# Gapless x and result, x transposed on TensorE alone, a padded router, and W2's second half and b2 issued later

## The chip, the cores and the metric

One core of one Trainium2 chip runs the whole program. The metric is the device time of one execution in microseconds, from three timed runs of the kernel before; one more execution was profiled.

## The reference, cut to what matters

x has 4 sequences of 512 tokens with 128 features. The block is a macaron: a feed-forward layer, an attention-like layer, the same feed-forward layer again, each on a layer-normalised input and each added back to x.

```python
x = x + 0.5 * ffn(layernorm(x))        # top-1 of 8 experts
x = x + attn(layernorm(x))             # exponential moving average instead of softmax attention
x = x + 0.5 * ffn(layernorm(x))
# ffn: logits = xn @ w_router; sel = argmax; wgt = softmax(logits)[sel]
#      out = wgt * (relu(xn @ w1[sel] + b1[sel]) @ w2[sel] + b2[sel])
```

All data are float32. The change touches how x comes in, the router's logits for the first feed-forward layer, the loads of the second weight matrices, and how the result goes out.

## The kernel before, in words

The five engines' programs are written out by hand, with semaphores between them; nothing is planned by a tool. The 2048 tokens are 16 tiles of 128, in 4 groups (g) of 4 tiles. The first feed-forward layer sends each token to one expert: tokens are sorted by expert into 23 tiles of 128 slots, gathered from DRAM in that order, run through their expert's weights, stored, and gathered back.

**Up to the first gather.** SP issues, in this order, the constants, x in three loads (groups 0, 1, and 2 with 3; line 240), the transposed second half of x, prepared by the host (XT, line 260), HALF, all of W1, all of W2 and b2. The tile X has 136 columns a token tile, 128 of x and 8 for later logits, so x lands in pieces of 512 bytes with gaps. TensorE runs five filler matmuls (`keep_warm`, line 466: 128x512 in f16 on zeros) while it waits for the constants, centres the router (line 649), runs two more fillers, transposes groups 0 and 1 (line 470), which ScalarE copies to XT (line 355), and takes the logits of all four groups: 16 matmuls of 128 tokens by 8 experts (`route`, line 480). A float32 matmul runs as two passes, so 16 matmuls stand in the trace as 32. Then six fillers run.

VectorE takes the layer norm's sums of groups 0 to 2 meanwhile (line 728). GpSimd makes the reciprocal roots (lines 291 and 293), ScalarE normalises a group (line 384) and issues its store to DRAM (line 346). When the logits are there, VectorE picks each token's expert (`choose`, lines 746 to 751), sums along the tiles (line 764), takes the last group's sums, and turns ranks into slots (lines 777 to 801). TensorE makes ranks (lines 487 to 489), runs 28 fillers, and makes the table of which row goes to which slot (line 496). VectorE casts it to row_of_slot (line 822), which releases GpSimd.

**The first gather.** `gather(0)` waits for row_of_slot and for all four stores of normalised rows, and then issues 23 indirect loads, one after the other (line 306). Tile j is transposed (line 505), multiplied by W1 (line 513), passed through relu (line 393), multiplied by W2 (line 523) and given b2 (line 850). TensorE waits for W2 before its first use, VectorE for b2.

The attention layer and the second feed-forward layer follow. The last combination (line 875, or lines 909 and 890 for the last three tiles) writes the result into X, and SP and ScalarE store it in six pieces, the last two of one tile each (line 253).

Of the kernel before, what the change touches and what calls it, by code (L numbers as in the profile page):

```python
# [55 lines left out]
def program(nc, x, xt, w1, b2, w2, attn, const, half, out):  # L56
    with ExitStack() as ctx:
# [20 lines left out]
        X = sb("X", [P, NT, HX])  # L78
        XN = sb("XN", [P, NT, H])
# [21 lines left out]
        router = sb("router", [P, E])  # L101
# [81 lines left out]
        def first_bank(g):  # L183
            return (psT, psH[0])[g]
# [12 lines left out]
        x_in, xt_in = sems("x_in", 3), sem("xt_in")  # L197
# [39 lines left out]
        def _(sp):  # L237
            def load_x(g0, g1, sem_):
                c = slice(g0 * TG, g1 * TG)
                sp.dma_start(X[:, c, 0:H], x_rows[:, c, :]).then_inc(sem_, 16)  # L240

# [101 lines left out]
        def _(act):  # L343
# [5 lines left out]
            def store_out(t0, t1):  # L349
                act.wait_ge(add_sb, t1)  # L350
                act.dma_start(out_rows[:, t0:t1, :], X[:, t0:t1, 0:H]).then_inc(out_st, 16)
# [28 lines left out]
            def normalise(n, g, part=range(TG)):  # L380
                act.wait_ge(rstd_sb[n], g + 1)
                for i in part:
                    t = g * TG + i
                    last = nc.scalar.activation(XN[:, t, :], X[:, t, 0:H], ACT.Identity, scale=rstd[:, t:t + 1],  # L384
                                                bias=nmr[:, t:t + 1])
                if part[-1] == TG - 1:
                    last.then_inc(xn1_sb if n == 1 else xn_sb[n // 2], 1)
# [21 lines left out]
            for g in range(2):  # L409
                evacuate(0, g, first_bank(g))  # L410
# [52 lines left out]
        def _(pe):  # L463
# [89 lines left out]
            def tile(k, j):  # L553
# [4 lines left out]
                if k == 0 and j == 0:  # L558
                    pe.wait_ge(w2_in, 16)
# [34 lines left out]
            def route_part(b):  # L594
# [7 lines left out]
                for i in range(TG):  # L602
                    last = nc.tensor.matmul(r_bank(b)[:, S_R + i * E:S_R + (i + 1) * E], XT[:, b, i * P:(i + 1) * P],
                                            router[:, :], start=True, stop=True)
# [42 lines left out]
            keep_warm(5, psV)  # L647
# [14 lines left out]
            for j in range(NJ):  # L662
                tile(0, j)
                if j == 4:
                    pe.wait_ge(aw_in, 16)
                    nc.tensor.matmul(psQ[:, 0:E], AW[:, A_OT:A_OT + H], router[:, :],
# [40 lines left out]
        def _(dve):  # L707
# [18 lines left out]
            def ln_sums(g):  # L726
                for i in range(TG):
                    last = v.bn_stats(bns[:, i, :], X[:, g * TG + i, 0:H])  # L728
                return mark(last)

            def ln_stats(n, g):
                dve.wait_ge(order, ln_sums(g))
# [140 lines left out]
            def combine(k, t):  # L873
                dve.wait_ge(yg_in[t], 16 * (k + 1))
                return v.scalar_tensor_tensor(X[:, t, 0:H], yg[:, t, :], half_w[:, t:t + 1], X[:, t, 0:H],  # L875
# [9 lines left out]
            def combine_out(t):  # L885
                if t < T_DIRECT:
                    combine(1, t).then_inc(add_sb, 1)
                else:
                    dve.wait_ge(yg_in[t], 32)
                    v.scalar_tensor_tensor(X[:, t, 0:H], yg[:, t, :], far_w[:, t - T_DIRECT:t - T_DIRECT + 1],  # L890
# [75 lines left out]
            def row_sums(b):  # L966
                dve.wait_ge(x2_sb, b + 1)
                dve.wait_ge(s_free, b + 1)
                return ln_sums(b)

            v.memset(idle[:, :], 0.0).then_inc(idle_sb, 1)  # L971
            v.memset(hot[:, :, 0:1], 0.0)
# [3 lines left out]
            v.tensor_copy(router[:, :], psG[:, 0:E]).then_inc(rw_sb, 1)  # L976
# [138 lines left out]
```

## Time and profile before

| what | value |
|---|---|
| median of three runs | 180.75 us (179.83 to 181.57) |
| the profiled execution, own time | 179.34 us |
| its span, first to last instruction | 177.5 us |
| PE busy | 162.8 us (92%) |
| VectorE, ScalarE, GpSimd busy | 111.8, 88.9, 97.5 us |
| chain that ended last | PE 50%, POOL 15%, DMA 14%, issue 8%, DVE 7%, ACT 3% |

PE is TensorE, PEld its weight loads, DVE VectorE, ACT ScalarE, POOL GpSimd, SP the queue that issues most transfers. Times in rows count from the span's start. A busy share says how long an engine had an instruction in it, not that the instruction was needed: fillers count too. The chain is followed back from the last instruction, at each step to what released it.

### The profile page before, as it was taken

The numbers are of one execution on the slowest core, as the hardware profiler recorded it, in microseconds if no ns is written. First come the engines' busy times: TensorE is split into PE (matmuls) and PEld (weight loads), VectorE is DVE, ScalarE is ACT, GpSimd is POOL, SyncE is SP. The second block draws the span as 40 slices with busy tenths as digits, with TensorE's granted clock in tenths as the row PEclk, the third lists the DMA queues.
The fourth block names the chain that finished last, engine by engine and source line by source line (L and its number), as shares of the span: only waits on it lengthen the run. The fifth ranks groups of instructions, "written<-read, shape, count | busy, mean of one in ns | idle before, by whom it ended". The sixth has DMA issues, their size and how long they took to land.

```text
span 177.5 us, 4062 instructions
## 1 busy us (share of the span) xinstructions
PE 162.8 (92%) x1175; PEld 134.5 (76%) x1175; DVE 111.8 (63%) x433; ACT 88.9 (50%) x274; POOL 97.5 (55%) x117
## 2 busy tenths in 40 slices
PE   7899996999999699999999998997999999999920
PEld 2795453999999699956867784454999999999920
DVE  1747974445655387678798998984456655456460
ACT  3381341656656455962625454850655655665500
POOL 5340227777777746784334060517777777756640
PEclk9999999999999999999999999999999999999995
DMA  4999951223369421220000011031233369533481
GB/s 98 324 395 399 402 197 44 72 78 96 84 62 74 124 76 46 82 71 15 15 0 4 0 59 61 6 118 44 63 85 82 99 62 70 117 85 81 116 166 55
DMA packets 16900, 18.32 MB, mean 103 GB/s; under 512 B 2320, under 2 KB 12176, under 8 KB 16880
## 3 DMA queue, kind: packets, MB, share of 16 engines
q1 hardware_dynamic: 12608, 11.05, 18.8%
q0 software_dynamic: 2496, 5.12, 17.8%
q10 hardware_dynamic: 1776, 1.90, 3.0%
q8 instruction: 11, 0.18, 0.4%
q14 instruction: 9, 0.07, 0.1%
HBM read 12.09 MB, written 5.96 MB: 102 GB/s over the span
## 4 chain that ended last, share of the span: by engine, by line
PE 50%; POOL 15%; DMA 14%; issue 8%; DVE 7%; ACT 3%; POOLq 1%; SPq 0%; DVEq 0%
PE psH L513 13%; PE psY L523 12%; POOL xg L306 12%; DMA yg<-y_rows,slot_row 5%; DMA xn_rows<-XN 4%; PE psH L608 3%; ACT XN L384 3%; DMA X<-x 2%; PE psV L574 2%; PE psD L591 2%; PE psT L505 2%; PE psQ L480 2%; PE psD L480 2%; POOL yg L315 2%; PE psQ L574 2%
## 5 line engine op out<-in xcount | busy, mean ns | idle before, releaser
L393 ACT ACTIVATE hid<-psH,w1c 128x128 f32<-128x128 f32 x184 | 52.6, 369 | 42.6 <-PE psH L513 42.6
L306 POOL DMA_INDIRECT xg<-xn_rows,row_of_slot x46 | 44.5, 967 | 25.1 <-issue 13.1
L513 PE MATMUL psH<-xgt,w1c 128*128 128x128 f32 x368 | 49.0, 276 | 0.1
L523 PE MATMUL psY<-W,hid 128*128 x352 | 46.7, 276 | 0.0
L513 PEld LDWEIGHTS psH<-xgt,w1c 128*128 128x128 f32 x368 | 44.7, 192 | 1.0 <-issue 1.0
L523 PEld LDWEIGHTS psY<-W,hid 128*128 128x128 f32 x352 | 42.8, 192 | 0.1
L315 POOL DMA_INDIRECT yg<-y_rows,slot_row x32 | 31.0, 967 | 14.8 <-DMA y_rows<-ys 8.2
L845 DVE COPY w1c<-W 128x516 f32 x46 | 20.8, 452 | 18.3 <-issue 6.5
L850 DVE TENSOR_TENSOR ys<-psY,B 128x128 f32<-128x128 f32 x44 | 12.8, 291 | 22.0 <-PE psY L523 21.3
L291 POOL TENSOR_TENSOR rstd<-vare,neg_half 128x4 f32<-128x4 f32 x12 | 12.5, 1040 | 21.5 <-DVE vare L740 21.4
L384 ACT ACTIVATE XN<-X,nmr,rstd 128x128 f32<-128x128 f32 x48 | 19.7, 482 | 8.4 <-POOL nmr L293 7.4
L466 PE MATMUL psH<-idle 128*128 128x512 f16 x84 | 18.8, 380 | 0.0
L505 PE MATMUL psT<-CST,xg 128*128 128x128 f32 x46 | 12.7, 277 | 4.0 <-DMA xg<-xn_rows,row_of_slot 2.1
L466 PEld LDWEIGHTS psH<-idle 128*128 128x128 f16 x84 | 8.2, 99 | 9.2
L835 DVE COPY xgt<-psT 128x128 f32<-128x128 f32 x46 | 13.0, 283 | 3.3 <-PE psT L505 3.2
L505 PEld LDWEIGHTS psT<-CST,xg 128*128 128x128 f32 x46 | 6.6, 144 | 6.2 <-issue 5.1
L875 DVE SCALAR_TENSOR_TENSOR X<-yg,half_w,X 128x128 f32<-128x128 f32 x29 | 9.2, 344 | 2.0 <-DMA yg<-y_rows,slot_row 2.0
L299 POOL TENSOR_TENSOR rstd_y<-vary,neg_half 128x4 f32<-128x4 f32 x4 | 4.1, 1016 | 10.5 <-DVE vary L939 10.5
L466 PE MATMUL psV<-idle 128*128 128x512 f16 x21 | 8.4, 531 | 1.2 <-DVE idle L971 1.2
L728 DVE BATCH_NORM_STATS2 bns<-X 128x6 f32<-128x128 f32 x32 | 6.9, 279 | 1.2 <-DMA X<-x 1.2
L401 ACT ACTIVATE gate<-psG 128x512 f32<-128x512 f32 x4 | 2.4, 597 | 9.0 <-PE psG L574 9.0
L355 ACT COPY XT<-psT 128x512 f32<-128x512 f32 x4 | 2.3, 586 | 7.6 <-PE psT L470 7.6
(162 smaller groups left out, 186.8 us busy)
## 6 DMA issues: line engine op xcount, KB each, us to landing
y_rows<-ys SPq DMA_DIRECT2D x43, 64.0 KB, 2.2
W<-w SPq DMA_DIRECT2D x1, 2064.0 KB, 11.3
W<-w SPq DMA_DIRECT2D x1, 2048.0 KB, 17.8
xn_rows<-XN ACTq DMA_DIRECT2D x4, 256.0 KB, 5.7
xn_rows<-XN SPq DMA_DIRECT2D x4, 256.0 KB, 2.4
xg<-xn_rows,row_of_slot POOLq DMA_INDIRECT x46, 2.8
X<-x SPq DMA_DIRECT2D x2, 256.0 KB, 4.3
X<-x SPq DMA_DIRECT2D x1, 512.0 KB, 5.9
```

The lines of the kernel that those rows point to most:

```text
L291: nc.gpsimd.tensor_tensor(rstd[:, c], vare[:, c], neg_half[:, :], ALU.pow).then_inc(pow_sb, 1)
L306: pool.indirect_dma_start(out=xg[:, j, :], out_offset=None, in_=xn_dram[k], in_offset=bass.IndirectOffsetOnAxis(ap=row_of_slot[:, j:j + 1] ...
L315: pool.indirect_dma_start(out=yg[:, t, :], out_offset=None, in_=y_dram[k][0:ready * P, :], in_offset=bass.IndirectOffsetOnAxis(ap=slot_row ...
L384: last = nc.scalar.activation(XN[:, t, :], X[:, t, 0:H], ACT.Identity, scale=rstd[:, t:t + 1], bias=nmr[:, t:t + 1])
L393: nc.scalar.activation(hid[:, u, c * P:(c + 1) * P], psH[u][:, c * P:(c + 1) * P], ACT.Relu, bias=w1c[:, j % RING, F + c:F + c + 1]).then_ ...
L466: nc.tensor.matmul(bank_[:, :], idle[:, 0:P], idle[:, :], start=True, stop=True)
L505: nc.tensor.transpose(psT[:, 0:P], xg[:, j, :], ident).then_inc(xg_ps[k], 1)
L513: last = nc.tensor.matmul(psH[j % 2][:, c * P:(c + 1) * P], w1c[:, j % RING, c * P:(c + 1) * P], xgt[:, j % HRING, :], start=True, stop=True)
L523: last = nc.tensor.matmul(y_bank(j)[:, 0:H], hid[:, j % 2, c * P:(c + 1) * P], W2[:, bass.ds(e, 1), c * H:(c + 1) * H].rearrange("p e n -> ...
L835: v.tensor_copy(xgt[:, j % HRING, :], psT[:, 0:P]).then_inc(xg_sb[k], 1)
L845: v.tensor_copy(w1c[:, j % RING, :], W1[:, e, :].rearrange("p e n -> p (e n)")).then_inc(w1_sb[k], 1)
L850: v.tensor_tensor(ys[:, j, :], y_bank(j)[:, 0:H], B2[:, e, :].rearrange("p e n -> p (e n)"), ALU.add).then_inc(y_sb[k], 1)
```

## The change

- x lands in a tile of its own without gaps (XIO); transposes, sums and normalising of the first layer read it there. The first combination reads XIO and writes X; the last reads X and writes XIO, from which the result is stored.
- The host's transposed half is gone. TensorE transposes all four groups, ScalarE copies all four, before it normalises the first one.
- TensorE's order becomes: six fillers, the router, one filler, transposes of groups 0 and 1, a wait for all of x, transposes of 2, logits of 0, transposes of 3, logits of 1, 2 and 3, six fillers.
- The router tile has 128 columns, 120 of them zero, and the first layer's logits are matmuls over all 128. Each one writes 128 columns, 8 further on than the one before.
- SP issues W1 and the first half of W2, then waits until three groups are normalised, and issues the second half and b2.

```diff
+        XIO = sb("XIO", [P, NT, H])
-        router = sb("router", [P, E])
+        router = sb("router", [P, P])
         def first_bank(g):
-            return (psT, psH[0])[g]
+            return (psT, psH[0], psH[1], psY)[g]
# SP
             def load_x(g0, g1, sem_):
-                sp.dma_start(X[:, c, 0:H], x_rows[:, c, :]).then_inc(sem_, 16)
+                sp.dma_start(XIO[:, c, :], x_rows[:, c, :]).then_inc(sem_, 16)
             def store_out(t0, t1):
-                sp.dma_start(out_rows[:, t0:t1, :], X[:, t0:t1, 0:H]).then_inc(out_st, 16)
+                sp.dma_start(out_rows[:, t0:t1, :], XIO[:, t0:t1, :]).then_inc(out_st, 16)
-            sp.dma_start(XT[:, 2:NG, :].rearrange("p g n -> p (g n)"), xt).then_inc(xt_in, 16)
-            sp.dma_start(W2[:, :, :], w2.rearrange("e p n -> p e n")).then_inc(w2_in, 16)
+            sp.dma_start(W2[:, 0:E // 2, :], w2[0:E // 2].rearrange("e p n -> p e n")).then_inc(w2_in, 16)
+            sp.wait_ge(xn_sb[0], NG - 1)
+            sp.dma_start(W2[:, E // 2:E, :], w2[E // 2:E].rearrange("e p n -> p e n")).then_inc(w2_in, 16)
             sp.dma_start(B2[:, :, :].rearrange("p e n -> p (e n)"), b2.partition_broadcast(P)).then_inc(b2_in, 16)
# ScalarE
             def normalise(n, g, part=range(TG)):
+                source = X if n else XIO
-            for g in range(2):
+            for g in range(NG):
                 evacuate(0, g, first_bank(g))
# TensorE
             def route(g):
-                if g < 2:
-                    pe.wait_ge(xt_sb[0], g + 1)
-                else:
-                    pe.wait_ge(xt_in, 16)
+                pe.wait_ge(xt_sb[0], g + 1)
                 for i in range(TG):
                     col = (g % 2 * TG + i) * E
-                    last = nc.tensor.matmul(logit_bank(g)[:, col:col + E], XT[:, g, i * P:(i + 1) * P],
+                    last = nc.tensor.matmul(logit_bank(g)[:, col:col + P], XT[:, g, i * P:(i + 1) * P],
                                             router[:, :], start=True, stop=True)
-                    pe.wait_ge(w2_in, 16)
+                    pe.wait_ge(w2_in, 32)
-            keep_warm(5, psV)
+            keep_warm(6, psV)
...
-            keep_warm(2, psV)
+            keep_warm(1, psV)
             for g in range(2):
                 pe.wait_ge(x_in[g], 16)
-                turn_x(X, g, first_bank(g), xt_ps[0])
+                turn_x(XIO, g, first_bank(g), xt_ps[0])
+            pe.wait_ge(idle_sb, 2)
             pe.wait_ge(rw_sb, 1)
-            for g in range(NG):
+            pe.wait_ge(x_in[2], 16)
+            for g in range(2, NG):
+                turn_x(XIO, g, first_bank(g), xt_ps[0])
+                route(g - 2)
+            for g in range(2, NG):
                 route(g)
             keep_warm(6, psV)
# VectorE
             def combine(k, t):
+                source, target = (X, XIO) if k else (XIO, X)
             v.memset(idle[:, :], 0.0).then_inc(idle_sb, 1)
+            v.memset(router[:, E:P], 0.0).then_inc(idle_sb, 1)
```

The second layer's uses of the router take its first 8 columns, as before. Layer norm's sums in the first layer read XIO, and those after it X.

## Rows read from the trace of the kernel before

**Rows 1.** Chain of waits, in order of time: start us, us, engine or transfer, tile, line.

```profile
7.37 3.37 PE psD L480 x16
10.74 3.43 PE psQ L480 x16
14.20 0.24 DVE rmax L746
...
20.76 4.05 DMA xn_rows<-XN
24.85 0.81 issue
25.67 1.16 POOL xg L306
...
71.88 0.89 PE psH L513 x8
```

**Rows 2.** Timeline, TensorE to the first gather: start us, us, line, count, idle time before.

```profile
1.18 2.31 PE L466 MATMUL psV<-idle 128*128 128x512 f16 x5 [1.18 <-DVE idle L971]
3.28 0.57 PE L649 MATMUL psG<-CST 128*128 128x8 f32 x2
3.71 1.01 PE L466 MATMUL psV<-idle 128*128 128x512 f16 x2
5.31 1.11 PE L470 MATMUL psT<-CST,X 128*128 128x128 f32 x4 [0.59 <-DMA X<-x]
6.26 1.11 PE L470 MATMUL psH<-CST,X 128*128 128x128 f32 x4
7.19 3.55 PE L480 MATMUL psD<-router,XT 128*128 128x8 f32 x16
10.60 3.56 PE L480 MATMUL psQ<-router,XT 128*128 128x8 f32 x16
14.01 2.72 PE L466 MATMUL psV<-idle 128*128 128x512 f16 x6
16.98 6.22 PE L466 MATMUL psH<-idle 128*128 128x512 f16 x28
```

**Rows 3.** Timeline, other engines and the queue that loads x, to the first tile.

```profile
1.16 1.52 SPq L240 DMA_DIRECT2D X<-x  x3
7.41 0.59 ACT L355 COPY XT<-psH 128x512 f32<-128x512 f32 x1 [0.36 <-PE psH L470]
8.41 1.65 ACT L384 ACTIVATE XN<-X,nmr,rstd 128x128 f32<-128x128 f32 x4 [0.42 <-POOL nmr L293]
10.49 1.65 ACT L384 ACTIVATE XN<-X,nmr,rstd 128x128 f32<-128x128 f32 x4 [0.43 <-ACT XN L384]
24.50 0.17 DVE L822 CAST row_of_slot<-psG 128x23 int32<-128x23 f32 x1
32.14 1.15 PE L523 MATMUL psY<-W,hid 128*128 x8
```

**Rows 4.** Timeline of TensorE in the attention layer: transposes, 8-column passes, and what follows.

```profile
80.72 0.60 PE L470 MATMUL psT<-CST,XN 128*128 128x128 f32 x4
81.16 0.96 PE L603 MATMUL psY<-router,XT 128*128 128x8 f32 x8
82.00 1.12 PE L574 MATMUL psV<-XT,AW 128*128 128x512 f32 x2
```

**Rows 5.** DMA issues: engine, count, KB each, median us from issue to landing.

```profile
xn_rows<-XN ACTq DMA_DIRECT2D x4, 256.0 KB, 5.7
X<-x SPq DMA_DIRECT2D x1, 512.0 KB, 5.9
CST<-const SPq DMA_DIRECT2D x1, 201.5 KB, 2.5
```

**Rows 6.** Windows: us, busy time of five engines, PE clock, DMA share, GB/s.

```profile
4.20:4.50 0.30, 0.30 (x2) 0.00 (x0) 0.00 (x0) 0.00 (x0) 0.00 (x0) 1.00 0.26 61
5.70:6.00 0.30, 0.30 (x3) 0.30 (x2) 0.30 (x3) 0.00 (x0) 0.00 (x0) 1.00 1.12 338
9.60:9.90 0.30, 0.30 (x3) 0.30 (x3) 0.18 (x2) 0.30 (x2) 0.13 (x2) 1.00 1.09 420
```

More of the change, by code:

```diff
@@ L53, with program @@
 A_END = A_DECAY + 1
-def program(nc, x, xt, w1, b2, w2, attn, const, half, out):
+def program(nc, x, w1, b2, w2, attn, const, half, out):
     with ExitStack() as ctx:
@@ L195, in program @@
         near_bank = [psD, psQ, psG]
-        x_in, xt_in = sems("x_in", 3), sem("xt_in")
+        x_in = sems("x_in", 3)
         w1_in, b2_in = sem("w1_in"), sem("b2_in")
@@ L350, in store_out @@
                 act.wait_ge(add_sb, t1)
-                act.dma_start(out_rows[:, t0:t1, :], X[:, t0:t1, 0:H]).then_inc(out_st, 16)
+                act.dma_start(out_rows[:, t0:t1, :], XIO[:, t0:t1, :]).then_inc(out_st, 16)
             def evacuate(n, g, bank_):
@@ L381, in normalise @@
                 act.wait_ge(rstd_sb[n], g + 1)
+                source = X if n else XIO
                 for i in part:
                     t = g * TG + i
-                    last = nc.scalar.activation(XN[:, t, :], X[:, t, 0:H], ACT.Identity, scale=rstd[:, t:t + 1],
+                    last = nc.scalar.activation(XN[:, t, :], source[:, t, 0:H], ACT.Identity, scale=rstd[:, t:t + 1],
                                                 bias=nmr[:, t:t + 1])
@@ L603, in route_part @@
                     last = nc.tensor.matmul(r_bank(b)[:, S_R + i * E:S_R + (i + 1) * E], XT[:, b, i * P:(i + 1) * P],
-                                            router[:, :], start=True, stop=True)
+                                            router[:, 0:E], start=True, stop=True)
                 last.then_inc(r_ps, 1)
@@ L665, in _ @@
                     pe.wait_ge(aw_in, 16)
-                    nc.tensor.matmul(psQ[:, 0:E], AW[:, A_OT:A_OT + H], router[:, :],
+                    nc.tensor.matmul(psQ[:, 0:E], AW[:, A_OT:A_OT + H], router[:, 0:E],
                                      start=True, stop=True).then_inc(wr_ps, 1)
@@ L724, in _, with ln_sums @@
             v = nc.vector
-            def ln_sums(g):
+            def ln_sums(source, g):
                 for i in range(TG):
-                    last = v.bn_stats(bns[:, i, :], X[:, g * TG + i, 0:H])
+                    last = v.bn_stats(bns[:, i, :], source[:, g * TG + i, 0:H])
                 return mark(last)
             def ln_stats(n, g):
-                dve.wait_ge(order, ln_sums(g))
+                dve.wait_ge(order, ln_sums(X if n else XIO, g))
                 ln_aggr(n, g)
@@ L874, in combine @@
                 dve.wait_ge(yg_in[t], 16 * (k + 1))
-                return v.scalar_tensor_tensor(X[:, t, 0:H], yg[:, t, :], half_w[:, t:t + 1], X[:, t, 0:H],
+                source, target = (X, XIO) if k else (XIO, X)
+                return v.scalar_tensor_tensor(target[:, t, 0:H], yg[:, t, :], half_w[:, t:t + 1], source[:, t, 0:H],
                                               ALU.mult, ALU.add)
@@ L889, in combine_out @@
                     dve.wait_ge(yg_in[t], 32)
-                    v.scalar_tensor_tensor(X[:, t, 0:H], yg[:, t, :], far_w[:, t - T_DIRECT:t - T_DIRECT + 1],
+                    v.scalar_tensor_tensor(XIO[:, t, :], yg[:, t, :], far_w[:, t - T_DIRECT:t - T_DIRECT + 1],
                                            X[:, t, 0:H], ALU.mult, ALU.add).then_inc(add_sb, 1)
@@ L968, in row_sums @@
                 dve.wait_ge(s_free, b + 1)
-                return ln_sums(b)
+                return ln_sums(X, b)
             v.memset(idle[:, :], 0.0).then_inc(idle_sb, 1)
+            v.memset(router[:, E:P], 0.0).then_inc(idle_sb, 1)
             v.memset(hot[:, :, 0:1], 0.0)
@@ L975, in _ @@
             dve.wait_ge(rw_ps, 1)
-            v.tensor_copy(router[:, :], psG[:, 0:E]).then_inc(rw_sb, 1)
+            v.tensor_copy(router[:, 0:E], psG[:, 0:E]).then_inc(rw_sb, 1)
             dve.wait_ge(x_in[0], 16)
@@ L1099 @@
         "x": np.ascontiguousarray(a["L0_attn_x"].reshape(NT, P, H).transpose(1, 0, 2).reshape(T, H)),
-        "xt": np.ascontiguousarray(a["L0_attn_x"].reshape(T, H)[2 * SEQ:].T),
         "w1": np.ascontiguousarray(np.concatenate([w1, b1], axis=2)),
```

## The prediction

> **What bounds the kernel now.** I read the chain of waits first, then the timeline to the first gather, the windows of the same stretch, and the DMA issues.
>
> The page's table says that TensorE is busy for 92% of the span. Before 25.67 us that number means little, since most of what it runs there is fillers. The chain shows the real limit of this stretch: from 7.37 it runs through the 16 logits matmuls on TensorE, two halves of 3.4 us each, to VectorE's first reduction at 14.20, and from there through routing to the first indirect load at 25.67 [rows 1]. Both ends of the gather's wait come almost together: row_of_slot is written at 24.50 + 0.17 = 24.67, the last store of normalised rows lands at 20.76 + 4.05 = 24.81, and 0.81 us of issue follow [rows 1, 3]. Both hang on the logits, because VectorE takes the last group's sums only after it has chosen experts. So the time from the last logits to the first gather, 25.67 - 14.20 = 11.47 us, moves as one piece with the logits, and all that follows the gather moves with it. The question is when the last logits come.
>
> **Which clock this stretch runs at.** The window's clock column reads 1.00 already at 4.20, but the column must not be trusted there [rows 6]. The same filler is its witness: six take 2.72 us where five take 2.31, so one costs 0.41 us, while 28 from 16.98 on take 6.22, 0.22 each [rows 2]. Up to about 16.9 us TensorE runs at the 1.2 GHz level, after that at 2.4. What stood just ahead of the rise were six fillers back to back. The seven fillers at the start, split by the router's two passes, were followed by no rise: the transposes and all the logits behind them are slow.
>
> The prices at both levels:
> - A transpose: (7.19 - 6.26)/4 = 0.23 us low [rows 2], (81.16 - 80.72)/4 = 0.11 high [rows 4].
> - An 8-column logits pass: (10.60 - 7.19)/16 = 0.213 low [rows 2], (82.00 - 81.16)/8 = 0.105 high [rows 4].
> - A 128-column pass high: 0.89/8 = 0.111 [rows 1]. At the low level the trace has none. Padding costs 6% at the high level; I take 6% at the low one too, 0.225. Its ends are 0.213 (nothing) and 0.213 + 120/512 of a filler's 0.41 = 0.31 (columns not hidden at all); the high level's near equality speaks for the first.
>
> **The change, part by part.**
>
> *x without gaps.* The three loads of x are issued from 1.16 to 2.68; TensorE sees the first at 5.31, and the third takes 5.9 us to land, so it is there at about 8.1 [rows 2, 3, 5]. While x comes in 512-byte pieces the DMA first nearly stops (61 GB/s at 4.20) and then runs at 338 GB/s with all engines full; pieces of 2 KB run at 420 by 9.60 [rows 6]. The constants, in whole rows of 1.6 KB, land in 2.5 us [rows 5]. From that, the third load's lower end is 2.2 + 2.5 + 311 KB at 400 GB/s (0.8) = 5.5 us, its upper end the 8.1 of now. I take 6.0, near the constants, because the gapless pieces are like theirs. The first load then lands near 3.9.
>
> *TensorE up to the last logits.* Six fillers from 1.18 at 0.43 (0.41 to 0.43) end at 3.76; the router's two passes take 0.43 and one filler 0.43, to 4.62. Groups 0 and 1, eight transposes at 0.23, end at 6.5. All of x is then there. What is left is 8 transposes and 32 padded passes, and 0.2 us to VectorE's reduction (10.60 + 16 x 0.213 = 14.0 now, against 14.20):
> - Low clock throughout: 1.9 + 7.2 + 0.2 = 9.3, the reduction at 15.8, 1.6 us later than now. The added transposes cost 1.9 and padding 0.4; the earlier start wins 0.7.
> - High clock from 6.5 on: 8 x 0.11 + 32 x 0.111 + 0.2 = 4.6, the reduction at 11.1, 3.1 us earlier.
>
> Everything hangs on the clock. Against now, TensorE has hardly a hole from 1.18 on: 0.59 us of waiting at 5.31 goes [rows 2], and 32 passes that stream 8 columns stream 128. I forecast that the rise comes at about the end of the first transposes. The row that speaks for it is the same sort of gapless run ahead of the rise at 16.9; the row that speaks against it is the start of before, whose seven fillers did nothing, but which had a hole and then thin passes behind it.
>
> *ScalarE* copies four groups before it normalises the first. With the last copy at about 9.0 (0.59 each, behind the transposes), three groups take 3 x 1.65 + 2 x 0.43 = 5.8 and end at 14.8 instead of 14.2 [rows 3]. The fourth waits for VectorE's sums anyway. Cost nothing, covered by that wait.
>
> *W2's second half and b2* are issued at about 14.8. Their 1.5 MB at 400 GB/s (3.9) and a landing like the constants' (2.5) end near 21.2; if all stays slow, near 23.2. TensorE's first use is at 32.14 [rows 3], 3.1 earlier in my case. Over 7 us are left, so the wait costs nothing. Behind it in SP's queue stands only the first tile's store, later still. The same 1.5 MB meet the last store of normalised rows, issued at 20.76 - 3.1 = 17.7. Before, that store took 4.05 us with the queues as full; I keep 4.05, to 21.7, beside row_of_slot at 24.67 - 3.1 = 21.6. Its ends are 2.5, and 5.7, the median of the four [rows 5].
>
> *The rest* costs nothing: clearing 120 columns runs before the constants arrive, the combinations keep their shapes, and the last pieces of the result are one tile each, in 512-byte pieces as now. The host's transposed half, no longer loaded, takes 0.5 MB off the queue behind x.
>
> **Sum.** 14.2 - 11.1 = 3.1 us off the gather, handed on whole. The profiled execution took 179.34 (its span 177.5, and 1.8 around it that stay), so 176.2 for one like it; it is the fastest of four, 1.41 below the median. From the median of 180.75 the sum is 177.6. The three runs spread by 1.7 us; a rise that comes later among the 28 fillers would do that, at 0.2 us for each slow one.
>
> **The rivals.**
>
> 1. *Transposes do not bring the clock up.* Then the logits start low at 6.5 + 0.9 = 7.4, and the padded passes must do it. If two groups of logits run low and two high, the reduction is at 7.4 + 1.8 + 0.9 + 1.8 + 1.8 + 0.2 = 13.9, 0.3 us earlier: 180.4. Its ends are 178.2 (rise at the first logits: 7.4 + 0.4 + 3.6 + 0.2 = 11.6) and 182.4 (none). For it: after eight transposes and seven fillers, the passes at 7.19 were still at 0.213 [rows 2]. Against it: those transposes had a hole ahead of them. The Trainium skill, "TensorE: Matmul & The Clock Gate", Part 4, says that transposes do not count as busy time in the way that other matmuls do; by that this rival would be the forecast, and the row at 7.19 agrees with it without proving it. Chance 0.27.
> 2. *The last store takes the place of row_of_slot.* If it lands 5.7 us after 17.7, at 23.4, the gather starts 0.8 later, at 24.2, and 1.5 of the 3.1 are left: 179.2. For it: 1.5 MB go in front of it. Against: before, 2.5 MB of W2 and b2 did. Chance 0.10.
> 3. *Slower: the clock stays low through the last logits*, because padded float32 passes do no more for it than thin ones. The reduction is at 15.8 if x is there by 6.5: 182.4. Each us that x comes later than 6.5 adds one, up to 8.1 + 9.3 = 17.4: 184.0. It decides when the passes are still 0.21 apart at the last group. For it: 32 passes in a row without a rise [rows 2]. Against: those had 8 columns. Chance 0.18; middle 183.2.
>
> That gapless rows change nothing in x's landing is part of 3; with the forecast's clock it gives 8.1 + 4.6 = 12.7, 1.5 earlier, 179.2, the upper end of the forecast.
>
> **How the numbers follow.** The forecast has 0.45, its own range 176.0 to 179.2 (the low end is the profiled execution's). A measurement of this kernel can tell 1%, 1.8 us. Faster by more: the forecast's 0.45, half of rival 2 and a little of rival 1, 0.53. Slower by more: rival 3 at most of its range, 0.17. Within 1%: 0.30. The range, 176.0 to 182.0, takes in the forecast, rivals 1 and 2, and leaves out most of rival 3.
>
> **What would show it.** In the changed kernel's timeline, the starts of line 470's first eight transposes and of line 480's passes: 0.11 us apart or 0.21. VectorE's second reduction of line 746 at 11.1 (forecast), 13.9, or 15.8 and more. The third load of x landing at 6.0. The first indirect load 11.5 us after that reduction; if it is later, the store of XN is the cause. W2's landing well before line 523's first pass. I would be wrong in the step on the clock if the fillers and transposes before 6.5 bring no rise, and in the step on x if TensorE waits behind the eighth transpose.

## The result: 0.75% slower, and where the 3 us went

The changed kernel takes 181.57 us (median of 7 runs, 179.49 to 182.29), beside 179.83 for the kernel before in the same comparison: a ratio of 1.0075, interval 1.0039 to 1.0110. Ratios here and below leave out slow executions, so they are not quotients of the medians, and some profiled executions lie above their kernel's median: the changed kernel's by 0.7 us, those of runs 6, 7, 10, 13 and 16 by 1.0 to 2.6. The forecast was 177.6. The profiled execution of the changed kernel took 182.29 (span 180.5), against 179.34 (span 177.5) for the one that the prediction rests on. So the two traces lie 3.0 us apart and the medians 1.7; the traces say where the time went, the medians how much of it is usual.

The chain of waits of the changed kernel, in order of time (start us, us, engine or transfer, tile, line), answers to [rows 1]:

```profile
2.10 6.53 DMA XIO<-x
9.86 1.71 PE psD L483 x8
...
15.13 0.24 DVE rmax L754
...
21.70 6.12 DMA xn_rows<-XN
...
31.81 0.31 PE psT L508
```

Two differences add up to the whole. VectorE's second reduction is at 15.13, where it was at 14.20: +0.93. The last store is issued at 21.70, where it was 20.76, the same 0.94 handed on. Then that store takes 6.12 us in the chain, not 4.05: +2.07. The first gather starts at 28.67 instead of 25.67, +3.00, and from there both spans have 151.8 us left. So the whole of the loss stands there already at the first gather.

TensorE's timeline (start us, us, line, count, idle time before) answers to [rows 2]:

```profile
6.15 1.12 PE L476 MATMUL psT<-CST,XIO 128*128 128x128 f32 x4 [1.57 <-DMA XIO<-x]
...
8.77 1.09 PE L476 MATMUL psH<-CST,XIO 128*128 128x128 f32 x4 [0.65 <-DMA XIO<-x]
9.65 1.92 PE L483 MATMUL psD<-router,XT 128*128 128x128 f32 x8
11.36 1.06 PE L476 MATMUL psY<-CST,XIO 128*128 128x128 f32 x4
12.21 1.10 PE L483 MATMUL psD<-router,XT 128*128 128x128 f32 x8
13.14 1.95 PE L483 MATMUL psQ<-router,XT 128*128 128x128 f32 x16
```

TensorE waits for x twice, 1.57 us ahead of the first transpose and 0.65 ahead of the ninth, where the prediction expected neither. The first eight padded passes take 1.92 us, or 1.71 to the start of what follows, 0.214 each: the 1.2 GHz level. The next eight, from 12.21, take 1.10, the last sixteen 1.95, 0.12 each: the 2.4 GHz level. In this execution the fillers and the first twelve transposes did not bring the clock up; it rose at about 12.3, among the padded passes.

The other engines and queues, same columns, answer to [rows 3]:

```profile
12.45 0.59 ACT L360 COPY XT<-psY 128x512 f32<-128x512 f32 x1 [1.97 <-PE psY L476]
12.93 1.65 ACT L390 ACTIVATE XN<-XIO,nmr,rstd 128x128 f32<-128x128 f32 x4
...
18.72 0.37 SPq L268 DMA_DIRECT2D W<-w  x1
...
21.70 0.33 ACTq L351 DMA_DIRECT2D xn_rows<-XN  x1
25.43 0.17 DVE L830 CAST row_of_slot<-psG 128x23 int32<-128x23 f32 x1
28.67 1.39 POOL L311 DMA_INDIRECT xg<-xn_rows,row_of_slot  x1 [8.69 <-DMA xn_rows<-XN]
```

ScalarE copies the fourth transposed group at 12.45 and starts the first normalisation at 12.93; before, that was at 8.41. So "three groups normalised" comes at 18.7, not at the 14.8 of the prediction, and W2's second half and b2 enter the queue 3 us ahead of the last store. row_of_slot is ready at 25.60, the gather waits 3 us longer, for the store.

What the store waits for stands in the DMA queues from 22.7 to 24.9 us (packets, MB, share of 16 engines; q1 moves what SP issues, q10 what ScalarE issues), and a window shows the engines just before (columns as in [rows 6]):

```profile
q1 hardware_dynamic: 341, 0.79, 103.0%
q10 hardware_dynamic: 3, 0.00, 0.1%
...
18.00:20.00 2.00, 2.00 (x11) 0.88 (x9) 1.90 (x12) 0.69 (x2) 1.21 (x2) 1.00 0.26 67
```

For 2.2 us SP's load has the engines to itself, though the store was issued at 21.70. From 18 to 20 us, just before, the same engines are nearly empty (share 0.26), since the load is let go only at 18.72; its bytes then stand ahead of the store.

The page's DMA issues (count, KB each, median us from issue to landing) answer to [rows 5]:

```profile
xn_rows<-XN ACTq DMA_DIRECT2D x4, 256.0 KB, 3.7
...
XIO<-x SPq DMA_DIRECT2D x1, 512.0 KB, 6.5
```

The gapless third load takes 6.5 us, where the gapped one took 5.9. The stores' median fell from 5.7 to 3.7 us, with the first of them in emptier queues; the one that counts rose from 4.05 to 6.12.

Two windows of the changed kernel (us, busy time of five engines, clock, DMA share, GB/s), the first beside [rows 6], the second past the first tile:

```profile
3.60:4.50 0.90, 0.90 (x4) 0.39 (x3) 0.17 (x1) 0.00 (x0) 0.00 (x0) 1.00 0.65 105
...
32.80:36.10 3.30, 3.30 (x15) 2.72 (x15) 0.95 (x3) 1.14 (x4) 2.63 (x3) 0.50 0.23 60
```

x still starts slowly, at 105 GB/s. (The 1.00 in its clock column is no witness: the transposes and passes that follow run at the low level.) And the late tile costs clock: TensorE waits for it up to 31.81, and from 32.8 to 36.1 it is granted 0.50 of full speed while it is busy throughout. Its first pass with W2 is 4.61 us later than before (36.75 for 32.14), 1.6 more than the gather. None of that is left at the end, for in the kernel before TensorE waits 1.58 us further on, and the attention layer starts 2.99 us later, as the gather does (a timeline row and a piece of the chain of before, and the same piece of the chain after):

```profile
61.59 0.30 PE L505 MATMUL psT<-CST,xg 128*128 128x128 f32 x1 [1.58 <-DVE xgt L835]
...
79.76 1.12 PE psD L591 x2
...
82.75 1.12 PE psD L594 x2
```

### The profile page after: what moved, and what is told of

It reads as the page before. It is cut to its first block, busy times and chain, and to the rows that moved or that the text cites. A ratio compares the mean times of both kernels' runs of the same rounds, so it can differ in the third digit from the quotient of the medians.

```text
span 180.5 us, 4081 instructions
## 1 busy us (share of the span) xinstructions
PE 162.5 (90%) x1183; PEld 135.0 (75%) x1183; DVE 111.7 (62%) x434; ACT 90.2 (50%) x276; POOL 97.1 (54%) x117
## 4 chain that ended last, share of the span: by engine, by line
PE 66%; DMA 13%; DVE 10%; issue 3%; POOL 2%; ACT 1%; SPq 1%; POOLq 1%; DVEq 0%
PE psH L516 22%; PE psY L526 20%; DMA XIO<-x 4%; DMA xn_rows<-XN 3%; PE psH L611 3%; PE psT L508 3%; DMA xg<-xn_rows,row_of_slot 3%; DMA yg<-y_rows,slot_row 2%; PE psV L577 2%; PE psD L594 2%; POOL yg L320 2%; PE psQ L577 2%; PE psD L483 1%; PE psG L577 1%; PE psY L606 1%
## 5 line engine op out<-in xcount | busy, mean ns | idle before, releaser
L516 PE MATMUL psH<-xgt,w1c 128*128 128x128 f32 x368 | 50.0, 280 | 0.1
L516 PEld LDWEIGHTS psH<-xgt,w1c 128*128 128x128 f32 x368 | 45.8, 196 | 1.0 <-issue 1.0
L390 ACT ACTIVATE XN<-X,nmr,rstd 128x128 f32<-128x128 f32 x32 | 13.2, 484 | 1.3 <-POOL nmr L298 1.2
L472 PE MATMUL psV<-idle 128*128 128x512 f16 x21 | 7.6, 484 | 1.2 <-DVE idle L980 1.2
L390 ACT ACTIVATE XN<-XIO,nmr,rstd 128x128 f32<-128x128 f32 x16 | 6.6, 483 | 2.1 <-POOL nmr L298 1.3
L884 DVE SCALAR_TENSOR_TENSOR X<-yg,half_w,XIO 128x128 f32<-128x128 f32 x16 | 5.2, 343 | 0.4 <-DMA yg<-y_rows,slot_row 0.4
```

The source lines that it names most:

```text
L390: last = nc.scalar.activation(XN[:, t, :], source[:, t, 0:H], ACT.Identity, scale=rstd[:, t:t + 1], bias=nmr[:, t:t + 1])
L472: nc.tensor.matmul(bank_[:, :], idle[:, 0:P], idle[:, :], start=True, stop=True)
L516: last = nc.tensor.matmul(psH[j % 2][:, c * P:(c + 1) * P], w1c[:, j % RING, c * P:(c + 1) * P], xgt[:, j % HRING, :], start=True, stop=True)
```

## Experiments

Theories. **S**: the deferral is the loss; W2's second half and b2, put ahead of the last store, delay it. **P**: the padded passes bring the clock up, thin ones do not. **G0**: rows without gaps are worth nothing. **E**: x is slow in its first microseconds by itself, whatever its pieces and whatever else is queued. Rivals stand in the expectations. Ratios are to the kernel before in the same comparison.

**1. The changed kernel without the deferral.**

```diff
-            sp.dma_start(W2[:, 0:E // 2, :], w2[0:E // 2]...).then_inc(w2_in, 16)
-            sp.wait_ge(xn_sb[0], NG - 1)
-            sp.dma_start(W2[:, E // 2:E, :], w2[E // 2:E]...).then_inc(w2_in, 16)
+            sp.dma_start(W2[:, :, :], w2.rearrange("e p n -> p e n")).then_inc(w2_in, 16)
...
-                    pe.wait_ge(w2_in, 32)
+                    pe.wait_ge(w2_in, 16)
```

> The changed kernel, but W2 in one transfer and b2 right behind W1, with no wait in SP's queue. Theory S (the store): of the 3.0 us by which the first gather starts later in the profile of the changed kernel (28.67 for 25.67), 0.9 come from later logits and 2.1 from the last store of normalised rows, which waits behind W2's second half and b2 and takes 5.9 us for 4.05; without the wait the store lands within 4.2 us of its issue, the gather starts about 11.5 us after the second reduction of the logits (near 26.6), and the time falls by about 2 us against the changed kernel, to 179.5 to 180.5. Rival L (the load): the queues are as full either way, the store still takes 5.5 us or more, and the time stays within 0.5 us of the changed kernel's 181.6.

Measured: 179.54 us (10 runs), ratio 0.9996 (0.9963 to 1.0028). Its timeline:

```profile
15.07 0.23 DVE L751 TENSOR_REDUCE rmax<-psQ 128x8 f32<-128x64 f32 x1 [0.25 <-PE psQ L480]
...
25.38 0.17 DVE L827 CAST row_of_slot<-psG 128x23 int32<-128x23 f32 x1
25.85 1.16 POOL L308 DMA_INDIRECT xg<-xn_rows,row_of_slot  x1 [5.93 <-DVE row_of_slot L827]
```

The reduction is where the changed kernel has it, and so is the store's issue, at 21.64. But the gather starts at 25.85, 2.8 us earlier, and what it waits for is row_of_slot: by then the store has landed; the engines, nearly empty from 18 to 20 us in the changed kernel, are full here (share 1.05 from 18.2 to 18.9). S holds: the deferral is the whole loss. The reduction that is 0.9 us late costs almost nothing, 0.18 us at the gather, since in the kernel before the gather waited for the store.

**2. The changed kernel with 8-column logits.**

```diff
-                    last = nc.tensor.matmul(logit_bank(g)[:, col:col + P], XT[...], router[:, :], ...)
+                    last = nc.tensor.matmul(logit_bank(g)[:, col:col + E], XT[...], router[:, 0:E], ...)
```

> The changed kernel with the first layer's logits over 8 columns, all else kept. Theory P (the padded passes raised the clock, at 12.3 us in the profile): with thin passes the clock stays at its low level until the fillers behind the logits, passes stay 0.21 us apart to the last one, the second reduction of the logits moves from 15.1 to about 17.6, and the time rises by about 2 us over the changed kernel (183 to 184). Rival T (the transposes or the gapless start raised it): the clock rises at the same place and the time does not change by more than 0.5 us.

Measured: 182.12 (4 runs), 1.0136 (1.0039 to 1.0234). Its timeline:

```profile
13.16 3.56 PE L483 MATMUL psQ<-router,XT 128*128 128x8 f32 x16
...
23.32 0.33 ACTq L351 DMA_DIRECT2D xn_rows<-XN  x1
...
28.14 1.16 POOL L311 DMA_INDIRECT xg<-xn_rows,row_of_slot  x1 [6.54 <-DMA xn_rows<-XN]
```

P held on the clock: the last sixteen passes are slow, 3.56 us instead of 1.95, and the reduction, at 16.76, is 1.63 us later. The time missed the 183 to 184 expected, only 0.55 above the changed kernel's: here the gather starts at 28.14, no later than there, because the store, issued later, meets less of the W2 load and lands 4.0 us after its issue. The padding is worth something at the reduction and nothing at the gather.

**3. The changed kernel with gapped rows**, x and the result back in X:

```diff
-                sp.dma_start(XIO[:, c, :], x_rows[:, c, :]).then_inc(sem_, 16)
+                sp.dma_start(X[:, c, 0:H], x_rows[:, c, :]).then_inc(sem_, 16)
...
-                source, target = (X, XIO) if k else (XIO, X)
+                source, target = X, X
```

> The changed kernel with x and the result in the tile with gaps again, in pieces of 512 bytes, all else kept. My prediction said that gaps delay x by some 2 us; the profile of the changed kernel shows the third load of x landing at 8.6 instead of 8.0. Theory G0 (the pieces do not set the landing, a lull of all transfers between 3.5 and 5.0 us does, in both kernels): the third load lands between 7.5 and 9 us, and the time stays within 0.7 us of the changed kernel's. Rival G1 (gapless rows do bring x sooner, something else in the change delays it): the third load lands at 10 us or later and the time rises by 1 us or more.

Measured: 181.32 (10 runs), 1.0096 (1.0073 to 1.0119), the same as the changed kernel. The row of its third load:

```profile
X<-x SPq DMA_DIRECT2D x1, 512.0 KB, 5.8
```

5.8 us with gaps, 6.5 without: G0 holds. Its profile shows the chain of the changed kernel again: W2's second half issued at 18.10, the last store at 22.13, the gather at 28.39, for the store.

**4. The changed kernel, nothing else loaded until x has landed.**

```diff
             load_x(2, NG, x_in[2])
+            sp.wait_ge(x_in[2], 16)
             sp.dma_start(HALF[:, :], half).then_inc(half_in, 16)
```

> The changed kernel with HALF and the weights issued only when all of x has landed; W1 then comes some 5 us later, which lengthens the run by an amount that is not the point. Theory E (the transfers of the first 5 us are slow by themselves, with 1 MB of x alone in the queues): x's third load still lands at 7.5 us or later, and the DMA engines are idle for a good part of 3.5 to 5.5 us. Rival H (the loads issued behind x share its engines and slow it): the third load lands at 6.5 us or earlier.

Measured: 183.32, one run, beside 179.22. One window:

```profile
3.60:4.50 0.90, 0.90 (x4) 0.39 (x3) 0.17 (x1) 0.00 (x0) 0.00 (x0) 1.00 0.34 96
```

With x alone in SP's queue its third load still takes 6.5 us, and the engines are busy a third of the time at 96 GB/s. E holds: neither the size of the pieces (run 3) nor later loads make x late. What does is not shown.

**5. The kernel before with the padded router alone.**

```diff
-        router = sb("router", [P, E])
+        router = sb("router", [P, P])
...
-                    last = nc.tensor.matmul(logit_bank(g)[:, col:col + E], XT[...],
+                    last = nc.tensor.matmul(logit_bank(g)[:, col:col + P], XT[...],
...
+            v.memset(router[:, E:P], 0.0).then_inc(idle_sb, 1)
```

> The kernel before with the padded router alone: 128-column passes for the first layer's logits, x transposed half by the host as before. Theory P: the clock rises in the middle of the passes, between 10 and 13.5 us; the second reduction of the logits comes at 12 to 13.3 instead of 14.2, and the gather and the end move with it: 1 to 2 us faster than before, 178 to 179. Rival: the rise needs the transposes too, the passes stay 0.21 us apart, and the time is that of before or up to 0.4 us more.

Measured: 179.92 (10 runs), 1.0009 (0.9988 to 1.0030). Its timeline:

```profile
12.09 0.23 DVE L747 TENSOR_REDUCE rmax<-psQ 128x8 f32<-128x64 f32 x1 [0.25 <-PE psQ L480]
...
18.65 0.33 ACTq L346 DMA_DIRECT2D xn_rows<-XN  x1
...
25.25 1.16 POOL L306 DMA_INDIRECT xg<-xn_rows,row_of_slot  x1 [8.31 <-DMA xn_rows<-XN]
```

The clock part came as forecast, the time (178 to 179) did not. The reduction, the store's issue and row_of_slot all come 2.1 us earlier, and the gather only 0.4: the store lands at 24.4 (25.25 - 0.81), 5.8 us after its issue. A window of the kernel before shows why, and it is one that I should have read:

```profile
7.00:20.00 13.00, 13.00 (x57) 9.41 (x56) 9.36 (x50) 6.49 (x17) 4.91 (x8) 1.00 1.04 394
```

From 7 to 20 us its DMA engines are full (share 1.04, 394 GB/s). A store issued earlier joins the same queue.

**6. The kernel before with the deferral alone**, W2 split at three groups normalised (the lines of the change):

> The kernel before with the split of W2 alone: second half and b2 issued when three groups are normalised, all else as before. Theory S: what the split does hangs on when the third group is normalised. Here that is at 14.2 us, 6.5 us ahead of the last store's issue at 20.8, so W2's second half and b2 are through before it, the store lands within 3 us, near 23.5, and the gather waits for row_of_slot (24.7) alone: it starts at 25.5 for 25.7, and the time is that of before within 0.5 us. Rival: transfers issued late always cost; the store lands later than 24.8 and the time rises by 0.5 us or more.

Measured: 179.78 (10 runs), 1.0001 (0.9971 to 1.0030). Its timeline:

```profile
14.70 0.37 SPq L266 DMA_DIRECT2D W<-w  x1
...
26.39 1.16 POOL L309 DMA_INDIRECT xg<-xn_rows,row_of_slot  x1 [7.36 <-DMA xn_rows<-XN]
```

Issued at 14.70, where the prediction put it, the load costs nothing that can be measured. It gains nothing either, and the theory missed the gather: expected at 25.5 behind row_of_slot, it starts at 26.39 in this execution, held by the store.

**7. Both, on the kernel before**: the router of 5 and the split of 6.

> The kernel before with the padded router and the split of W2, x as before (gaps, half transposed by the host). With the padded router alone row_of_slot came 2.1 us earlier (22.56 for 24.67) and the gather only 0.4 (25.25), since the last store, issued at 18.65, landed at 24.4 behind W2 and b2. Theory S+P: with the split at three groups (14.0 us) the 1.5 MB are through near 18.7, the store lands near 21.5, the gather follows row_of_slot at 23.5, and the time falls by about 2 us against before, to 177.5 to 178.3. Rival: the store still meets W2's second half, lands after 23.5 and less than 1 us is won.

Measured: 179.60 (10 runs), 0.9981 (0.9945 to 1.0017); missed, the rival was right. Its timeline:

```profile
18.45 0.33 ACTq L349 DMA_DIRECT2D xn_rows<-XN  x1
...
27.06 1.16 POOL L309 DMA_INDIRECT xg<-xn_rows,row_of_slot  x1 [10.32 <-DMA xn_rows<-XN]
```

row_of_slot is written at 22.36; the store lands at 26.25 (27.06 - 0.81), 7.8 us after its issue.

**8. The changed kernel, the load after all four groups are normalised.**

```diff
-            sp.wait_ge(xn_sb[0], NG - 1)
+            sp.wait_ge(xn_sb[0], NG)
```

> The changed kernel with W2's second half and b2 issued when all four groups are normalised, together with the last store rather than 3 us ahead of it. Theory S: the store is no longer behind 1.5 MB; it lands within 4 us of its issue, the gather follows row_of_slot (near 26.3), b2 and W2 land near 28 to 29, before their first use near 32.5, and the time is about 2 us below the changed kernel's, 179.3 to 180.3, like without the wait. Rival: sharing the engines delays the store as much as queueing behind, and the time stays at 181 to 182; or b2 comes too late for the first tile and stalls VectorE.

Measured: 181.86 (4 runs), 1.0124 (1.0051 to 1.0196); missed. The wait now releases W2's second half and the last store at the same moment:

```profile
22.35 0.40 ACTq L351 DMA_DIRECT2D xn_rows<-XN  x1
22.35 0.37 SPq L268 DMA_DIRECT2D W<-w  x1
...
28.14 1.16 POOL L311 DMA_INDIRECT xg<-xn_rows,row_of_slot  x1 [7.50 <-DMA xn_rows<-XN]
```

Being issued together is not being ahead: the store lands 5.0 us later, and the gather still waits for it.

**9. The changed kernel with the host's transposed half back** (groups 2 and 3 loaded, not transposed, and five and two fillers, as before; gapless rows, padding and the deferral at three groups stay):

```diff
+            sp.dma_start(XT[:, 2:NG, :].rearrange("p g n -> p (g n)"), xt).then_inc(xt_in, 16)
...
-            for g in range(NG):
+            for g in range(2):
                 evacuate(0, g, first_bank(g))
...
-            for g in range(2, NG):
-                turn_x(XIO, g, first_bank(g), xt_ps[0])
-                route(g - 2)
-            for g in range(2, NG):
+            for g in range(NG):
                 route(g)
```

> The changed kernel with the host's transposed half back: gapless rows, padded router, split of W2 at three groups, but XT loaded for groups 2 and 3, two groups transposed and copied, fillers 5 and 2. So this tells what transposing x on TensorE alone costs. Theory X: that part is the one that hurts; without it the logits run on from group 0, the clock rises in their midst, the second reduction comes near 12.5, the third group is normalised near 14.5 instead of 18.7 since ScalarE copies two groups less in front, and the time falls by about 2 us below before, 177.5 to 178.5. Rival: gapless rows or the split cost on their own, and the time stays at 179.5 or more.

Measured: 179.24, 0.9960 (0.9933 to 0.9986), above the 177.5 to 178.5 expected. Its timeline:

```profile
12.00 0.22 DVE L753 TENSOR_REDUCE rmax<-psQ 128x8 f32<-128x64 f32 x1 [0.47 <-PE psQ L486]
...
25.91 1.16 POOL L311 DMA_INDIRECT xg<-xn_rows,row_of_slot  x1 [9.06 <-DMA xn_rows<-XN]
```

The transposes on TensorE delay the reduction by 3.1 us (15.13 against 12.00). In all profiles with padded passes it comes at 15.07 to 16.39 where TensorE transposes all of x (seven), at 11.43 to 12.51 where half comes from the host (nine). Through the four copies ahead of the normalisations they also move the deferred load from 14.58, near the place where 6 had it, to 18.72. Taken back, the loss is gone; the gather is still the store's.

**10 to 13. The load after all four stores have landed.** The same line, in four kernels:

```diff
-            sp.wait_ge(xn_sb[0], NG - 1)
+            sp.wait_ge(xn_out[0], 16 * NG)
```

In the changed kernel:

> The changed kernel with W2's second half and b2 issued only when all four stores of normalised rows have landed. With four groups normalised as the point, the store and W2 were issued together, and the store's first packet left 2.1 us after its issue, so that kernel won nothing. Theory Q: whatever is issued ahead of the last store or with it delays the store, and the gather waits for the store. Now nothing is: the store lands 2.5 to 3 us after its issue near 21.7, the gather follows row_of_slot near 25.9, W2 and b2 land near 31, just in time, and the time is 179.0 to 180.0. Rival: W2 or b2 come too late for the first tile and the time stays above 180.5.

In the kernel before, split:

> The kernel before with W2's second half and b2 issued when all four stores have landed, thin router. Theory Q: the store then lands near 23.5 instead of 24.8, the gather follows row_of_slot (24.67) and starts near 25.0 to 25.2 instead of 25.7: 0.3 to 0.7 us faster than before. Rival: no change, or slower because W2 meets the first gathers.

In the kernel before, split, with the padded router:

> The kernel before with the padded router and W2's second half and b2 issued when all four stores have landed. Theory Q+P: the padded passes bring row_of_slot to 22.5; the store, issued near 18.6 with only W1 and W2's first half ahead of it, lands near 21.5 to 22; the gather starts near 23, 2.5 us earlier than before, and the time is 177.0 to 178.0. Rival: the store still lands after 23.5 because W1 and W2's first half run until 19, and less than 1.5 us is won; or b2 and W2 land after 29 and eat the gain.

In the kernel of 9:

> As the one before it, with x and the result in gapless rows. If gapless rows are worth nothing, as the kernel with gaps in place of them said, both have the same time within 0.4 us, 177.0 to 178.0; if they help by fewer and larger packets ahead of the store, this one is the faster by 0.5 us or more.

Measured, in one comparison whose kernel before took 181.06: the changed kernel 181.27, 1.0027 (0.9982 to 1.0072); before 181.12, 1.0025 (0.9977 to 1.0073); before with padding 179.46, 0.9915 (0.9872 to 0.9959); the kernel of 9 178.70, 0.9890 (0.9828 to 0.9951). The load, the gather and the first tile in the kernel before with padding:

```profile
22.00 0.37 SPq L266 DMA_DIRECT2D W<-w  x1
...
23.26 1.16 POOL L309 DMA_INDIRECT xg<-xn_rows,row_of_slot  x1 [5.93 <-DVE row_of_slot L826]
29.89 0.31 PE L508 MATMUL psT<-CST,xg 128*128 128x128 f32 x1 [4.37 <-DMA xg<-xn_rows,row_of_slot]
```

All four times missed the forecasts. In all four the store no longer holds the gather: it waits for row_of_slot. But the load, issued at 22.00, now runs ahead of the gathered rows: the first tile reaches TensorE 6.6 us after its gather starts (5.6 to 7.3 in the other three), where before it took 2.9 (25.67 to 28.53). The wait has moved one transfer further.

**14, 15. The load after the first gathered tile**, b2 early, in the changed kernel and in the kernel of 9:

```diff
-            sp.wait_ge(xn_sb[0], NG - 1)
+            sp.wait_ge(xg_in[0], 16)
             sp.dma_start(W2[:, E // 2:E, :], ...)
```

> The changed kernel with b2 issued right behind W2's first half, and W2's second half issued when the first gathered tile has landed. Theory Q (bytes ahead of the last store and of the first gathers are what costs): the store lands within 3.5 us of its issue near 21.7 to 22.5, the gather follows row_of_slot, the first tile reaches TensorE near 28.7 to 29.5 instead of 31.8, and the time is 178.5 to 180. W2's second half then lands near 33, about the time of its first use, and may cost up to 1 us. Rival: the logits' delay alone keeps it at 181 or more.

> The same placing of b2 and W2, with the second half of x transposed by the host as before, gapless rows and padded router. Theory Q: the reduction comes at 12.1, row_of_slot at 22.5, the first tile reaches TensorE near 26, 2.5 us earlier than before; W2's second half lands near 30, 0.5 to 1 us after its first use would be; the time is 2 us or more below before, ratio 0.986 to 0.99. Rival: the wait for W2 eats it and the ratio is no better than the 0.989 with W2 behind the last store.

Measured: 182.56 (4 runs), 1.0145 (1.0070 to 1.0220), and 179.70 (12 runs), 1.0011 (0.9981 to 1.0041); both missed. The second one's timeline:

```profile
25.70 0.37 SPq L270 DMA_DIRECT2D W<-w  x1
25.82 0.30 PE L512 MATMUL psT<-CST,xg 128*128 128x128 f32 x1 [1.36 <-DMA xg<-xn_rows,row_of_slot]
...
31.32 0.33 PE L512 MATMUL psT<-CST,xg 128*128 128x128 f32 x1 [3.05 <-DMA xg<-xn_rows,row_of_slot]
```

The first tile is 2.7 us earlier than before, and the third waits 3.05 us behind W2. My theory that the first tile's time sets the end fell with this: an early first tile gains nothing if a later one waits.

**16 to 18. Is the gain of the late load real?** The comparison of 10 to 13 had a kernel before at 181.06, the other comparisons 179.65 to 179.97. So two of its kernels were measured again, unchanged, and with them the kernel before with gapless rows and padding and no deferral (the lines of 3, the other way round, and of 5).

> The kernel before with the padded router, W2's second half and b2 issued only when all four stores of normalised rows have landed, measured a second time. Theory L (the late load is worth 0.85% here): the ratio to the kernel before lies at 0.988 to 0.994 again. Rival J (the first comparison ran beside executions of the kernel before with a median of 181.06 us, where other comparisons had 179.9): the time is again near 179.4 us, but the ratio is 0.996 to 1.000. By the profile's spans (178.0 against 177.5) I hold J for likelier.

> The changed kernel with groups 2 and 3 of x again transposed on the host, and W2's second half and b2 issued when all four stores have landed, measured a second time. Theory L: the ratio is 0.986 to 0.993. Rival J: the time is again near 178.7 us, and the ratio 0.992 to 0.997 beside a kernel before at 179.9.

> The kernel before with gapless rows for x and the result and the padded router, the host's transposed half and the early load of all of W2 and b2 kept. If gapless rows are worth nothing and the last store waits behind W2 and b2 (theories G0 and S), it goes as with the padded router alone: second reduction at 12.1, last store issued at 18.7 and landing near 24.4, first gather at 25.3, ratio 0.998 to 1.003. Rival: gapless rows do give something beside a faster logits stage, 178.5 us, ratio 0.992 to 0.996.

Measured beside 179.77: 178.78 (9 runs), 0.9959 (0.9925 to 0.9993); 178.60 (12 runs), 0.9938 (0.9910 to 0.9965); 180.14 (12 runs), 1.0026 (0.9996 to 1.0056). Both intervals lie below 1, so there is a gain, about half of what the first comparison gave: 0.4% and 0.6%. Rival J was right for the second kernel; the first one's ratio lies between what L and J allowed it. The third confirms G0 and S: with W2 and b2 early, its second reduction is at 12.32 and its gather at 26.33 (expected at 25.3), for the store.

The best kernel of the study is that of 13 and 17: gapless rows, padded router, the host's half, the late load. It beats the kernel before by about 1.1 us (0.6%), and so the changed kernel, at 1.0075, by more.

## Why the prediction was wrong

*W2's second half and b2 cost nothing; the store keeps 4.05 us.* This is the step that made the kernel slower. The gather's wait was given as row_of_slot at 21.6 and the store at 21.7; measured are 25.6 and 27.82 (21.70 + 6.12). The store was priced by what it took in the kernel before, without asking what would stand ahead of it at its own moment. Of the 2.5 MB that the prediction set ahead of it there, 0.83 MB were still to move when it was issued (q1 from 20.76 on); in the changed kernel it was 1.32 MB (q1 from 21.70 on). It took 6.12 us in the chain, more than the upper end of 5.7, and run 1, which takes the deferral alone away, gives back the whole 0.75%. Rival 2 had the mechanism and 0.10, but I set it on top of a gain of 3.1 that did not come. Behind it is a row not read: the engines full from 7 to 20 us. What is taken out of that stretch goes ahead of something later: the last store (the change, runs 7 and 8), the first tile (10 to 13), the third tile (14 and 15); and the place it leaves stands empty (share 0.26 from 18 to 20 us in the changed kernel).

*When three groups are normalised.* The 14.8 became 18.7. Copying four groups first was costed at nothing because the fourth normalisation waits anyway; the wait that hid it does not hide the release of the load. At 14.70 the same load costs nothing that can be measured (run 6).

*x lands at 6.0.* It landed at about 8.6; the upper end was 8.1. The size of the pieces was never what made x late (run 3). Of the 4.03 us by which the reduction missed its forecast (15.13 against 11.1), 2.27 are this: TensorE begins group 2 at 8.77 instead of 6.5.

*The clock rises after the first transposes.* It rose at about 12.3, not at 6.5. The other 1.76 are this: from the third load's landing to the reduction it took 6.36 us instead of 4.6, with the first padded passes at 0.214 and the last at 0.12. That is rival 1's order. The row behind the forecast, six fillers ahead of a rise, was about fillers, and transposes are not fillers. Run 10, which has the same instructions up to the logits, shows both halves of it in another execution:

```profile
6.65 0.66 PE L476 MATMUL psH<-CST,XIO 128*128 128x128 f32 x4
8.88 1.09 PE L476 MATMUL psH<-CST,XIO 128*128 128x128 f32 x4 [1.57 <-DMA XIO<-x]
...
14.02 2.34 PE L483 MATMUL psQ<-router,XT 128*128 128x128 f32 x16
```

There the fillers alone had brought the clock up: four transposes took 0.66. Then came 1.57 us of waiting for x, the transposes behind it took 1.09, and the clock came up again only during the last sixteen padded passes (2.34 for sixteen, where 1.95 is the price of the high level); the reduction came at 16.39. Run 14 goes the same way, with 1.56 us of waiting and the reduction at 16.27. So in these two an early rise was no use, since x came late. The Trainium skill, "TensorE: Matmul & The Clock Gate", Part 4, which I had set beside rival 1 (transposes do not count like other matmuls), agrees with both traces: no rise stands right behind transposes alone.

*Padding costs at most 6%.* Right: at the low level a padded pass takes 0.214 us (1.71/8 in the chain after), a thin one 0.214 too (3.43/16 in [rows 1]), and with padding the clock is up for the last logits, without it not (runs 2 and 5).

*The gather moves as one piece with the logits.* Wrong by itself, so the forecast's 3.1 would not have been handed on whole even with x and the clock as forecast: run 5 moves the logits by 2.1 us and the gather by 0.4. Two ends that arrive 0.14 us apart are two limits, and one of them, the store, does not hang on the logits alone.

Not settled: why x is slow in its first microseconds, and what makes the late load a little faster by the medians. No profile shows that gain: the spans of runs 12 and 17 are 178.0 and 177.4, beside 177.5, and their first tiles come 1.4 and 0.5 us later than before.

## What to carry to other kernels

Before a load is moved, read the DMA share of the stretch it leaves and of the one it enters: where the engines are full it will go ahead of something, and the first small transfer that is issued behind it pays; where it leaves the engines empty, that time is lost. When two waits end within a fraction of a microsecond, a faster engine gains only what the other one allows, so price both at their new moments. A release condition is a point in another engine's program: work put ahead of it there moves the release, even if it costs that engine nothing.

## What the runs showed of the hardware

- A small transfer waits behind bulk loads that another engine issued. The last 256 KB store of normalised rows takes 3.0 us from issue to landing where the load waits for it (run 12: from 19.05 to 22.00, when the load goes out), 4.05 in the kernel before, 6.12 in the changed one and 7.8 in run 7, by when it is issued relative to W2 and b2. For gathered rows issued by POOL behind W2, TensorE waited 3 to 5 us (runs 12, 13, 15), 1.3 in the kernel before.
- A float32 pass costs the same with 8 or 128 moving columns at the low level: 0.214 us (3.43/16 thin, 1.71/8 padded).
- Where the clock first rises differs between executions. In nine of the twenty profiles it is up at the first transposes already (0.66 us for four, not 1.1), in the other eleven it rises later, in the changed kernel's at about 12.3.
- Padded passes keep the clock where thin ones lose it. Of those nine profiles, two have thin passes next (runs 6 and 11), and the clock falls at about 8 us with TensorE busy; five have padded passes next (7, 9, 13, 15 and 16), and it stays up until past 28; two wait for x first (10 and 14), and it falls at about 8. Two windows of run 6, thirteen instructions in 1.52 us at full speed, then half of it:

```profile
4.60:7.90 3.30, 1.52 (x13) 1.18 (x12) 2.05 (x14) 0.65 (x2) 0.40 (x1) 1.00 1.01 297
8.00:18.10 10.10, 10.10 (x42) 7.61 (x42) 7.00 (x40) 5.37 (x13) 3.55 (x7) 0.50 1.04 395
```

- A wait for a late tile can be followed by a stretch at the low clock: in the changed kernel 3.3 us at 0.50. Its price, 1.6 us at the first pass with W2, was taken up by a wait of TensorE that the kernel before has later on.
